# Differential attention: the next head's keys are loaded in the third iteration of a head instead of the second

## The diff under test

SyncE's program for a head had the next head's eight key loads in the second iteration (`c` = 1), two behind each tile's query loads, and the values' load behind the last two of them. Now the key loads stand in the third iteration (`c` = 2), in the same places behind its tiles. The values' load keeps its place in the second. The inner loop over the third and fourth iteration is written out.

```diff
--- before.py
+++ after.py
@@ -605,18 +605,18 @@
             for n in range(4):
                 load_k(0, n // 2, n % 2)
             loads(0, 0, v_head=0)
-            loads(0, 1, next_head=1)
-            for c in range(2, BPB):
-                loads(0, c)
+            loads(0, 1)
+            loads(0, 2, next_head=1)
+            loads(0, 3)
             with sp.Fori(1, HEADS - 1) as g:
                 loads(g, 0)
-                loads(g, 1, next_head=g + 1, v_head=g)
-                with sp.Fori(2, BPB) as c:
-                    loads(g, c)
+                loads(g, 1, v_head=g)
+                loads(g, 2, next_head=g + 1)
+                loads(g, 3)
             loads(HEADS - 1, 0)
             loads(HEADS - 1, 1, v_head=HEADS - 1)
-            for c in range(2, BPB):
-                loads(HEADS - 1, c)
+            loads(HEADS - 1, 2)
+            loads(HEADS - 1, 3)
             for n in range(PAIRS - 5, PAIRS):
                 results(n // 2, n % 2)
             for j in range(2):
```

## What the kernel has to compute

```python
xn = layernorm(x)                                   # x: (2, 2048, 512), 16 heads of 32
q1, k1, q2, k2, v = (heads(xn @ w.T) for w in (q1_w, k1_w, q2_w, k2_w, v_w))
attn1 = softmax(q1 @ k1.T / sqrt(32))               # per batch and head: 2048 x 2048
attn2 = softmax(q2 @ k2.T / sqrt(32))
out = (attn1 - lam * attn2) @ v
x + out @ o_w.T + moe_ffn(xn)                       # 32 experts, 4 per token, and a shared one
```

## The kernel as it stood

| | before |
|---|---|
| median of 3 runs | 4868.65 us (4863.91 to 4871.13) |
| profiled execution, its own time | 4868.68 us |
| span of its trace | 4867.1 us |
| TensorE (PE) busy | 4475.5 us, 92% |
| VectorE (DVE) busy | 3444.2 us, 71% |
| ScalarE (ACT) busy | 3295.0 us, 68% |
| GpSimd (POOL) busy | 2623.9 us, 54% |
| key loads, 256 KB each | 256, median 5.8 us from issue to landing |
| query loads, 32 KB each | 2048, median 4.0 us from issue to landing |

### Profiler output for the unedited kernel

One profiled execution on the slowest core, in us unless ns is written; L12 is line 12 of the kernel. 1 busy time (PEld: TensorE's weight loads), 2 busy tenths in 40 slices (PEclk: granted clock), 3 DMA queues, 4 the chain that ended last, 5 costly groups with the idle time before them and its releaser, 6 DMA issues. The chain is left out here.

```text
span 4867.1 us, 112307 instructions
## 1 busy us (share of the span) xinstructions
PE 4475.5 (92%) x32592; PEld 3379.5 (69%) x32592; DVE 3444.2 (71%) x7046; ACT 3295.0 (68%) x4730; POOL 2623.9 (54%) x3291
## 2 busy tenths in 40 slices
PE   8999799899989999999889989998998999999998
PEld 6888566666666666666666666666667999997767
DVE  4444499999999999999999999999994222231115
ACT  3333499999999999999999999999993111121111
POOL 2222477777777777777777777877780000000110
PEclk9999899999999999999999999999999999998999
DMA  8665677877787778777877787778764100104977
GB/s 279 204 204 190 160 154 155 167 153 152 157 168 148 151 151 165 152 153 156 165 153 155 156 165 154 154 157 169 146 140 111 39 34 30 39 28 160 283 211 285
DMA packets 523055, 748.38 MB, mean 154 GB/s; under 512 B 133363, under 2 KB 341235, under 8 KB 520960
## 3 DMA queue, kind: packets, MB, share of 16 engines
q0 software_dynamic: 89984, 356.88, 37.5%
q1 hardware_dynamic: 411904, 365.73, 27.1%
q10 hardware_dynamic: 21120, 25.17, 1.5%
HBM read 281.50 MB, written 160.71 MB: 91 GB/s over the span
## 5 line engine op out<-in xcount | busy, mean ns | idle before, releaser
L728 ACT ACTIVATE attend_p<-attend_p,attend_nmax 128x2048 f32<-128x2048 f32 x1024 | 2062.8, 2014 | 135.5 <-DVE attend_p L762 135.1
L657 PE MATMUL attend_p_t<-attend_ident,attend_p 128*128 128x128 f32 x8192 | 1380.9, 281 | 211.9 <-ACT attend_aT L719 181.2
L637 PE MATMUL attend_p_s<-attend_k,attend_q 128*128 (+1 forms) x4096 | 1468.1, 440 | 26.8 <-DMA attend_q<-qd 20.3
L657 PEld LDWEIGHTS attend_p_t<-attend_ident,attend_p 128*128 128x128 f32 x8192 | 965.6, 141 | 758.4 <-ACT attend_aT L719 368.8
L762 DVE TENSOR_SCALAR_CACHE_REDUCE attend_p<-attend_p_s,attend_low 128x1024 f32<-128x1024 f32 x1024 | 1309.8, 1279 | 68.7 <-PE attend_p_s L637 55.1
L762 DVE TENSOR_SCALAR_CACHE_REDUCE attend_p<-attend_p_s 128x1024 f32<-128x1024 f32 x1024 | 1243.2, 1214 | 40.4 <-PE attend_p_s L637 39.6
L719 ACT ACTIVATE attend_aT<-attend_p_t 128x512 f32<-128x512 f32 x1536 | 866.6, 596 | 109.5 <-PE attend_p_t L657 107.0
L837 POOL TENSOR_TENSOR attend_p<-attend_p 128x512 f32<-128x512 f32 x512 | 806.5, 1575 | 0.0
L831 POOL TENSOR_SCALAR attend_p<-attend_p,attend_coef 128x1536 f32<-128x1536 f32 (+1 forms) x512 | 685.7, 1339 | 107.5 <-POOL attend_coef L826 107.5
L637 PEld LDWEIGHTS attend_p_s<-attend_k,attend_q 128*128 128x128 f32 x4096 | 628.5, 194 | 47.2 <-issue 34.2
L671 PE MATMUL attend_p_o<-attend_aT,attend_v 128*32 128x256 f32 x8192 | 554.4, 388 | 74.2 <-DMA attend_v<-vd 73.2
(11 more groups left out here) (169 smaller groups left out, 6689.4 us busy)
## 6 DMA issues: line engine op xcount, KB each, us to landing
attend_p<-attend_p POOLq DMA_DIRECT2D x256, 768.0 KB, 6.0
attend_p<-attend_p POOLq DMA_DIRECT2D x256, 512.0 KB, 4.8
attend_k<-kd SPq DMA_DIRECT2D x256, 256.0 KB, 5.8
attend_q<-qd SPq DMA_DIRECT2D x2048, 32.0 KB, 4.0
qd<-project_both SPq DMA_DIRECT2D x64, 512.0 KB, 2.8
kd<-project_both SPq DMA_DIRECT2D x64, 512.0 KB, 2.8
experts_ewg<-in_wge SPq DMA_DIRECT2D x32, 704.0 KB, 6.2
experts_ewu<-in_wue SPq DMA_DIRECT2D x32, 704.0 KB, 7.6
```

The lines of the kernel that those rows point to most:

```text
L637: last = pe.matmul(p_s[n % 2][:, c * 512:(c + 1) * 512], q[t][:, n // 2, :], k[:, bass.ds((i // BPB) % 2, 1), n // 2, at:at + 512].rearran ...
L657: last = pe.matmul(p_t[n % 2][:, c, :], p[t][0][:, at:at + P], ident[:, :], start=True, stop=not twice, is_transpose=True)
L728: act.activation(p[t][m][:, :], p[t][m][:, :], ACT.Exp, bias=nmax[:, t, m:m + 1], scale=-1.0, accum_out=sums[:, t, m:m + 1]).then_inc(expd, 1)
```

## Measured

Change in run time: -2.4%.

The changed kernel takes 4756.49 us (median of 4 runs, 4754.05 to 4758.52) against 4869.89 us for the kernel before in 4 runs (4863.91 to 4900.61). The ratio is 0.9755, with a 95% interval of 0.9713 to 0.9796: faster by 113 us between the medians. The profiled execution has a span of 4756.9 us against 4867.1 us, 110.2 us less. Of these, 104.6 us lie between VectorE's first multiplication of results and its last (598.06 to 3672.03 us before, 593.69 to 3563.09 after). The other 5.6 us lie outside the heads, mostly ahead of that first multiplication, which came at 592.7 to 594.5 us in all four kernels of the experiments, wherever their keys stood. So they are no effect of the change that a run here shows.

A forecast was written before the change was run, and what follows sets the result against it. It took the four engines as chained tile by tile, so all the saving is on the path: 5.2 - 1.0 = 4.2 us per head, times 30 heads, is 126 us; 4868.65 - 126 = 4743 us, range 4718 to 4775.

The forecast's parts named there:

- The last head as a model of the new schedule: Last head's values' load, no keys around it: lands in 3.6 us with no recorded wait, the changed schedule in small.
- The wait costs more than its length: Second iteration of each head: TensorE's 2.4 us wait costs more, because scores for VectorE and ScalarE dry up behind it.
- The size of the excess: Per head: 97.2 us between values' loads against 92.0 us without keys or values, from result stores; excess 5.2 us.
- What the keys still cost: Third iteration: moved key loads still meet additions through the DMA engines; 1.0 us per head stays.
- The loop written out: Inner loop over third and fourth iteration: touches only SyncE's own instructions, given nothing.

## Review

### Why the prediction was right, and which term was too large

The prediction was 4743 us with a range of 4718 to 4775. Measured were 4756.5 us, so the direction and the range held, and the gain was 113 us where 126 were forecast.

**The main cause.** Before, TensorE stood still for the values 2.4 us in each of 30 heads, 73.2 us in all, because their load was issued behind two key loads of 256 KB, left 0.9 us later than it could and took 6.3 us to land. Beside 16 of these waits the clock granted to TensorE also fell to half, which made those heads another 1.9 us longer each. With the keys moved away the load leaves with the signal that frees its buffer and lands in 3.5 us, and both the wait and the falls of the clock are gone. Three runs bear this out. With the loads of the values left out and the keys in their old place the kernel took 4759.3 us, nearly as good as with moved keys (4756.5). With the values issued ahead of just the last two key loads it took 4769.5 us, and 13.3 us of the wait were left. With only the loop written out it took 4877.0 us, in which no change can be measured.

**The last head as a model of the new schedule: right.** The prediction took the last head of the kernel before, which loads its values without keys around, as the changed schedule in small: landing in 3.6 us, no wait. All heads after the change do this, with a median of 3.5 and a longest of 4.2 us. The margin is thin. TensorE's first product with the new values followed 4.25 us after the load's issue (2079.22 - 2074.97). TensorE's timeline there:

```profile
2078.57 0.71 PE L637 MATMUL attend_p_s<-attend_k,attend_q 128*128 x2
2079.22 1.07 PE L671 MATMUL attend_p_o<-attend_aT,attend_v 128*32 128x256 f32 x16
```

**The wait costs more than its length: right in sum, not in its reason.** The prediction counted the whole lengthening of a head and not the 2.4 us alone, and a head did become 3.5 us shorter (97.2 to 93.7). Its reason was that scores for VectorE and ScalarE dry up behind the wait. The traces show another. In the kernel before, the 14 heads in which the clock stayed at full took 96.2 us, 2.5 more than after the change: just the length of their wait (2.4 us). The 16 heads in which it fell to half took 98.1 us with the same wait. So what the wait cost beyond its length came with the clock, which the prediction did not name. It was in the sum all the same, because the sum was taken from whole heads.

**The size of the excess: too large, the step that missed.** The prediction set a head without keys or values' load at 92.0 us, from the distance of two result stores on SyncE's timeline, 46.0 us for four pairs of tiles. With the key loads cut to 16 KB a head measured 92.5 us. VectorE's multiplications of the results, before those two stores in the same trace, say the same:

```profile
694.41 0.23 DVE L786 TENSOR_TENSOR attend_o_out<-attend_p_f,attend_keep 128x64 f32<-128x64 f32 x1
...
740.70 0.22 DVE L786 TENSOR_TENSOR attend_o_out<-attend_p_f,attend_keep 128x64 f32<-128x64 f32 x1
```

They are 46.29 us apart, or 92.6 per head. SyncE issues the stores in its own order between query loads, so the one store left 4.0 us after its multiplication and the other 3.8 (and up to 7.1 elsewhere in that head). The excess was thus 97.2 - 92.5 = 4.7 us and not 5.2, and 0.5 us times 30 heads is 15 us. It was made of the wait itself (2.4 us per head), the clock (1.9 us in 16 of the 30 heads, 1.0 per head) and the keys (1.2 us).

**What the keys still cost: near, with some luck.** The prediction let 1.0 us per head stay for the keys that meet the additions through the DMA engines. It is 93.7 - 92.5 = 1.2 us, another 6 us over 30 heads, and the kernel takes 32.3 us less when the keys' bytes are taken away. But the 1.0 us was TensorE's wait for the additions in a single head. Between 700 and 3400 us after the change that wait is 20.7 us, 0.7 per head, and with small key loads it is 0.3 us in all. So a head grew by more than the wait that the prediction priced it by. The Trainium skill, "DMA: Bandwidth & Descriptors", section "Issuing engines are not separate DMA queues", says that copies started by different engines run on the same 16 DMA engines and interleave. This case agrees, with those 20.7 and 0.3 us: SyncE's keys slow GpSimd's additions.

**How the errors add up.** The two terms together made the forecast 21 us too large, 126 where the heads gave 105 (30 times 3.5). The miss was only 13 us, because the times fell by 8 us more than the heads account for. In the traces that is 5.6 us outside the heads, which the change does not explain.

**The loop written out: right.** It was given nothing, and alone it gave a ratio of 1.0006 (0.9982 to 1.0031).

### What to carry to other kernels

In a queue shared by loads of unlike urgency, look for the one whose buffer is single: its load can't start early, so nothing large may be issued just ahead of it, and a swap of two neighbours may be worth as much as moving the whole group (101 of 113 us here). A stage whose last or first round lacks one of the loads is an experiment already run; read it before building one. Take the length of a round from the engine that paces it, not from the queue that issues loads, since an error of 0.5 us in a round counts 30 times. And where a wait seems to cost more than its length, compare the granted clock of the rounds before putting the rest down to the pipeline.

### What the runs showed that I had not expected

The same wait had two prices. In one head of the kernel before, TensorE waited 2.43 us and went on at full clock; in another it waited 2.42 us and then ran at about half. The stretches after the two waits, four microseconds each (busy us and counts of PE, PEld, DVE, ACT, POOL, then the granted clock, DMA share and GB/s):

```profile
2144.00:2148.00 4.00, 3.16 (x32) 2.41 (x33) 0.94 (x3) 1.74 (x4) 3.94 (x4) 1.00 1.04 216
...
1553.00:1557.00 4.00, 3.13 (x23) 1.87 (x23) 0.00 (x0) 1.11 (x3) 3.88 (x4) 0.51 1.06 221
1557.00:1561.00 4.00, 4.00 (x19) 3.34 (x19) 2.27 (x5) 2.04 (x3) 0.00 (x0) 0.64 0.77 157
```

Sixteen products with the values took 1.07 us in the first case and 1.93 in the second (TensorE's timeline):

```profile
2144.84 1.07 PE L671 MATMUL attend_p_o<-attend_aT,attend_v 128*32 128x256 f32 x16 [2.43 <-DMA attend_v<-vd]
...
1553.87 1.93 PE L671 MATMUL attend_p_o<-attend_aT,attend_v 128*32 128x256 f32 x16 [2.42 <-DMA attend_v<-vd]
```

The pair took 14.66 us with the clock up and 16.38 us with it down (VectorE's results at 1541.31 and 1557.69). The Trainium skill, "TensorE: Matmul & The Clock Gate", section "Part 1: The HAM clock gate (the "warmup" mystery)", names two rates, 2.4 GHz and half of it. The 0.51 of the second stretch agrees: that is the 1.2 GHz level over nearly all of it.

The whole heads differ too. From the multiplication that starts the pairs with keys to the same one a head later, the head with the clock down took 99.08 us and the one with the clock up 96.32:

```profile
1529.05 0.23 DVE L786 TENSOR_TENSOR attend_o_out<-attend_p_f,attend_keep 128x64 f32<-128x64 f32 x1
...
1628.13 0.23 DVE L786 TENSOR_TENSOR attend_o_out<-attend_p_f,attend_keep 128x64 f32<-128x64 f32 x1
...
2120.04 0.23 DVE L786 TENSOR_TENSOR attend_o_out<-attend_p_f,attend_keep 128x64 f32<-128x64 f32 x1
...
2216.36 0.23 DVE L786 TENSOR_TENSOR attend_o_out<-attend_p_f,attend_keep 128x64 f32<-128x64 f32 x1
```

Measured in this way over 30 heads of each trace, and sorted by whether the granted clock fell within the head:

| kernel | heads, clock at full | us per head | heads, clock fell | us per head | mean wait for the values, us |
|---|---|---|---|---|---|
| before | 14 | 96.2 | 16 | 98.1 | 2.4 |
| only the loop written out | 17 | 96.1 | 13 | 97.9 | 2.4 |
| values ahead of the last two key loads | 30 | 94.0 | 0 | | 0.4 |
| no values' load after the first head | 29 | 93.6 | 1 | 95.9 | none |
| keys moved | 30 | 93.7 | 0 | | none |

So a wait of 2.4 us costs its own length where the clock holds, and about 2 us more where it falls. It falls in about half of the heads of the first two kernels and in one of the 90 heads of the other three. The mean granted clock of the runs was 0.986 to 0.988 with the values ahead of the last keys, much the same as without any wait, against 0.980 in the traced run of before.

This is also how the kernels with the long wait scatter. The kernel before took 4857.52 to 4893.77 us over 13 runs, and its mean granted clock was 0.982 in the fastest and 0.974 in the slowest, with the others nearly in order between them. The kernel with only the loop written out shows the same, from 0.982 at 4856.96 us to 0.974 at 4893.03. The changed kernel stayed within 4754.05 to 4758.52 us over 4 runs, all at 0.988. No run here set how often the clock falls, and what decides it in a single head stays open.
